# Affinities before projections, table entries by fours, and a deeper slot pipeline, in a normalised recurrent layer with a mixture of experts

### What is the reference?

```python
xn = layernorm(x)
# attention without a softmax, causal
q, k, v = xn @ Wq, xn @ Wk, xn @ Wv            # by heads; q and k divided by their norms per head
beta = sigmoid(xn @ Wb + bb)
scores = tril((q @ k.T) * beta_of_keys)
s = (scores @ v) @ Wo
# one expert per token
aff = xn @ centroids.T ; eid = argmax(aff)
alpha = sigmoid(sum(xn * centroids[eid]))
xln = layernorm(xn) * ln_g[eid] + ln_b[eid]
ffn = relu(xln @ w1[eid] + b1[eid]) @ w2[eid] + b2[eid]
g = silu(xn + alpha * ffn)
out = x + s * g
```

### What was edited?

The affinities get a matrix of their own (8 wide) and are computed for a group of tiles right after the turns; wide projections fill in between. Normalisation and places use the same four groups (4, 8, 12 and 8 tiles), and short VectorE work of other groups stands between dependent steps. Engines load table entries four at a time. SP issues w1 as well as rows, with rows six slots ahead. The w2 product comes two slots behind the hidden product, with more buffers of rows and xl. Four outer products, in four buffers, are made between writes of slots 24 to 33. TensorE runs six idle products before the first slot. In the attention the output product and the gated sum come four tiles behind (before: two), and the last tiles have PSUM banks of their own.

```diff
-RL = 12
+RL = 16
 RB = 3
+XB = 4
+AHEAD = 6
+LAG = 4
 RG = 8
+KB = 4
+OUTERS_FROM = 24
+AB = 6
 SEQS_HALF = SEQS // 2
 
-LAST = 3
-
-NORM_GROUPS = (slice(0, 2 * TPS), slice(2 * TPS, 4 * TPS), slice(4 * TPS, NT))
-PLACE_GROUPS = (slice(0, TPS), slice(TPS, 3 * TPS), slice(3 * TPS, 6 * TPS), slice(6 * TPS, NT))
+LAST = 1
+
+GROUPS = (slice(0, TPS), slice(TPS, 3 * TPS), slice(3 * TPS, 6 * TPS), slice(6 * TPS, NT))
...
-        xT = sb("xT", [D, TPS, P])
-        kv = sb("kv", [P, 2, KVW])
+        xT = sb("xT", [D, NT, P])
+        kv = sb("kv", [P, KB, KVW])
-        aT = sb("aT", [P, 2, P])
+        aT = sb("aT", [P, AB, P])
-        s_ps = bank[:, 7, 0:D]
+        s_ps = [bank[:, 7, 0:D]] * (NT - LAG + 1) + [bank[:, i, 0:D] for i in (4, 5, 0)]
+        aff_ps = [bank[:, 6 + i % 2, 0:E * c].rearrange("p (n e) -> p n e", e=E) for i, c in enumerate(counts)]
...
+        def four(table, s, engine, most):
+
+            ins, values = nc.values_load_multi_w_load_instructions(
+                table[0:1, s:s + 4], engines=[engine], min_val=0, max_val=most,
+                skip_runtime_bounds_check_because="the tables' values are counts of experts, and rows bounded by the last pad's")
+            return values
...
-            def load_rows(s):
+            def load_w1(s, e):
+                if s >= WR:
+                    sp.wait_ge(hT_ps_ok, s - WR + 1)
+                sp.dma_start(w1s[s % WR][:, :], w1[bass.ds(e, 1), :, :].rearrange("o d f -> d (o f)")).then_inc(w1_in[s % WR], 16)
+
+            def load_rows(s, r):
                 if s >= RL:
                     sp.wait_ge(gate_out[(s - RL) % RG], 16 * ((s - RL) // RG + 1))
-                r = sp.value_load(srow_i[0:1, s:s + 1], min_val=0, max_val=E * REGION - P)
                 sp.dma_start(rows[:, s % RL, :], table[bass.ds(r, P), :]).then_inc(rows_in[s % RL], 16)
 
             sp.wait_ge(tables_ok, 1)
@@ -223,13 +244,24 @@
             for e in range(E):
                 r = sp.value_load(pad_at_i[0:1, e:e + 1], min_val=e * REGION, max_val=e * REGION + TOKENS)
                 sp.dma_start(table[bass.ds(r, P), :], pad_rows[:, :]).then_inc(pad_in, 16)
+            experts = four(sexp_i, 0, mybir.EngineType.SP, E - 1)
             for s in range(WR):
-                e = sp.value_load(sexp_i[0:1, s:s + 1], min_val=0, max_val=E - 1)
-                sp.dma_start(w1s[s % WR][:, :], w1[bass.ds(e, 1), :, :].rearrange("o d f -> d (o f)")).then_inc(w1_first[s], 16)
+                load_w1(s, experts[s])
+            places = four(srow_i, 0, mybir.EngineType.SP, E * REGION - P)
             sp.wait_ge(pad_in, 16 * E)
             sp.wait_ge(scat_in, 16 * NT)
-            for s in range(SLOTS):
-                load_rows(s)
+            for s in range(WR + AHEAD):
+                if s % 4 == 0 and s:
+                    places = four(srow_i, s, mybir.EngineType.SP, E * REGION - P)
+                load_rows(s, places[s % 4])
+            for s in range(WR, SLOTS):
+                if s % 4 == 0:
+                    experts = four(sexp_i, s, mybir.EngineType.SP, E - 1)
+                load_w1(s, experts[s % 4])
+                if s + AHEAD < SLOTS:
+                    if (s + AHEAD) % 4 == 0:
+                        places = four(srow_i, s + AHEAD, mybir.EngineType.SP, E * REGION - P)
+                    load_rows(s + AHEAD, places[(s + AHEAD) % 4])
...
             def outer_product(n):
                 if n % TPS == 0:
                     pool.wait_ge(v_ok, n // TPS + 1)
-                if n >= 2:
-                    pool.wait_ge(pre_ok, n - 1)
+                if n >= KB:
+                    pool.wait_ge(pre_ok, n - KB + 1)
                 k3 = proj[:, n, CK:CK + D].rearrange("p (h d) -> p h d", d=DH)
                 v3 = proj[:, n, CV:CV + D].rearrange("p (h e) -> p h e", e=DH)
-                g.tensor_tensor(kv[:, n % 2, :].rearrange("p (h e d) -> p h e d", d=DH, h=H),
+                g.tensor_tensor(kv[:, n % KB, :].rearrange("p (h e d) -> p h e d", d=DH, h=H),
                                 k3.unsqueeze(2).to_broadcast([P, H, DH, DH]),
                                 v3.unsqueeze(3).to_broadcast([P, H, DH, DH]), ALU.mult).then_inc(kv_ok, 1)
 
@@ -295,28 +325,19 @@
                 g.indirect_dma_start(gates[:, :], bass.IndirectOffsetOnAxis(ap=rows[:, s % RL, RID:RID + 1].bitcast(I32), axis=0),
                                      gate[:, s % RG, :], None, bounds_check=TOKENS - 1,
                                      oob_is_err=False).then_inc(gate_out[s % RG], 16)
-            def load_w1(s):
-                e = pool.value_load(sexp_i[0:1, s:s + 1], min_val=0, max_val=E - 1)
-                pool.wait_ge(hT_ps_ok, s - WR + 1)
-                g.dma_start(w1s[s % WR][:, :], w1[bass.ds(e, 1), :, :].rearrange("o d f -> d (o f)")).then_inc(w1_in[s % WR], 16)
-
-            pool.wait_ge(tables_ok, 1)
-            load_w1(WR)
             for s in range(SLOTS):
-                if s + WR + 1 < SLOTS:
-                    load_w1(s + WR + 1)
                 write(s)
-                if s >= SLOTS - 2:
-                    outer_product(s - (SLOTS - 2))
+                if s >= OUTERS_FROM and s % 3 == 0 and (s - OUTERS_FROM) // 3 < KB:
+                    outer_product((s - OUTERS_FROM) // 3)
...
+            out_xT_till(GROUPS[0].stop)
+            out_proj_till(1)
+            gates_of_tokens(0)
+            rough_scales(1)
+            out_proj_till(3)
+            out_xT_till(GROUPS[1].stop)
+            out_proj_till(5)
+            gates_of_tokens(1)
+            rough_scales(2)
+            out_proj_till(9)
+            out_xT_till(GROUPS[2].stop)
+            rough_scales(3)
+            out_proj_till(11)
+            gates_of_tokens(2)
+            out_proj_till(15)
+            out_xT_till(GROUPS[3].stop)
+            out_proj_till(18)
+            gates_of_tokens(3)
+            out_proj_till(20)
+            act.wait_ge(pj_ok, TPS)
+            squares(0)
+            out_proj_till(24)
+            act.wait_ge(pj_ok, 2 * TPS)
+            squares(1)
+            out_proj_till(NT)
             act.wait_ge(pj_ok, NT)
-            squares(0)
-            squares(1)
-            gates_of_tokens(3)
             for b in range(2, SEQS_HALF):
                 squares(b)
             gates_of_keys(0)
-            rough_norms(0)
...
+            def affinities(i, n):
+                pe.wait_ge(xT_ok, n + 1)
+                if n == GROUPS[i].start and i >= 2:
+                    pe.wait_ge(pos_ok, i - 1)
+                t.matmul(aff_ps[i][:, n - GROUPS[i].start, :], xT[:, n, :], cent_T[:, :], start=True, stop=True).then_inc(aff_ok, 1)
+
             def project(n):
-                pe.wait_ge(xT_ok, n + 1)
                 if n >= 4:
                     pe.wait_ge(pj_ok, n - 3)
-                t.matmul(bank[:, n % 4, 0:PW], xT[:, n % TPS, :], wcat[:, :], start=True, stop=True).then_inc(pj_ps_ok, 1)
+                t.matmul(bank[:, n % 4, 0:PW], xT[:, n, :], wcat[:, :], start=True, stop=True).then_inc(pj_ps_ok, 1)
...
+            def turn_group(i):
+                group = GROUPS[i]
+                turn_xn(group.start)
+                turn_xn(group.start + 1)
+                for n in range(group.start, group.stop):
+                    if n + 2 < group.stop:
+                        turn_xn(n + 2)
+                    affinities(i, n)
...
+            turn_group(0)
+            pe.wait_ge(w_in, 64)
+            project_till(1)
+            ranks(0)
+            project_till(3)
+            turn_group(1)
+            project_till(6)
+            ranks(1)
+            project_till(9)
+            turn_group(2)
+            project_till(13)
+            ranks(2)
+            project_till(15)
+            turn_group(3)
+            project_till(19)
+            ranks(3)
+            project_till(NT)
...
             def output_product(n):
                 pe.wait_ge(aT_ok, n + 1)
-                if n:
+                if n and n < NT - LAG + 1:
                     pe.wait_ge(u_ok, n)
-                t.matmul(s_ps, aT[:, n % 2, :], wo_sb[:, :], start=True, stop=True).then_inc(s_ps_ok, 1)
+                t.matmul(s_ps[n], aT[:, n % AB, :], wo_sb[:, :], start=True, stop=True).then_inc(s_ps_ok, 1)
...
-                if n >= 2:
-                    output_product(n - 2)
+                if n >= LAG:
+                    output_product(n - LAG)
...
+            pe.wait_ge(bias_ok, 1)
+            pe.wait_ge(tables_ok, 1)
+            pe.wait_ge(pos_ok, len(GROUPS))
+            pe.wait_ge(scat_in, 16 * NT)
+            stay_awake(6)
             transpose_x(0)
             transpose_x(1)
-            pe.wait_ge(bias_ok, 1)
-            pe.wait_ge(pos_ok, len(PLACE_GROUPS))
-            e = expert_of(0)
-            for s in range(SLOTS + 1):
+            for s in range(SLOTS + 2):
                 if s < SLOTS:
                     hidden(s)
                 if s + 2 < SLOTS:
                     transpose_x(s + 2)
-                if s >= 1:
```

(194 more changed lines are left out.)

240 lines of the change are left out of this document (102 added, 138 removed).

### Where does the old version spend its time?

The page is one execution under the profiler, slowest core; times in us unless marked ns, Lnnn a source line. Parts: engine busy times, 40 slices in busy tenths (PEclk is TensorE's granted clock), DMA queues, the critical chain, the costliest instruction groups (busy, mean ns, idle before and its releaser), DMA issues.

```text
span 263.2 us, 5189 instructions
## 1 busy us (share of the span) xinstructions
PE 214.4 (81%) x1245; PEld 157.7 (60%) x1245; DVE 199.6 (76%) x453; ACT 98.6 (37%) x281; POOL 166.9 (63%) x183
## 2 busy tenths in 40 slices
PE   5978898500088998989999994999999999999962
PEld 5734456500078998989899992555555555555531
DVE  5988855968527888976566661799999999989992
ACT  1467786438236454545455430112111111111110
POOL 3006377777103777676777768878878888878820
PEclk9999999965559999999999999799999999999997
DMA  7892011124534667666666630650010001001011
GB/s 194 226 306 72 21 51 51 55 92 116 170 67 131 175 186 195 166 186 175 186 189 184 171 102 13 184 147 21 20 31 22 20 20 30 22 20 30 20 32 30
DMA packets 27580, 27.18 MB, mean 103 GB/s; under 512 B 3736, under 2 KB 22611, under 8 KB 27552
## 3 DMA queue, kind: packets, MB, share of 16 engines
q1 hardware_dynamic: 21808, 13.19, 18.6%
q0 software_dynamic: 5072, 13.43, 17.4%
q10 hardware_dynamic: 672, 0.23, 0.4%
HBM read 19.96 MB, written 7.34 MB: 104 GB/s over the span
## 4 chain that ended last, share of the span: by engine, by line
PE 41%; DVE 24%; issue 10%; DMA 9%; POOL 9%; ACT 2%; POOLq 2%; SPq 1%; DVEq 0%; ACTq 0%
PE bank L558 12%; PE bank L598 9%; DVE m L857 7%; PE bank L607 6%; DVE attn L864 6%; DMA w1s<-in_L_ffn_w 5%; POOL expert_rows L275 5%; PE bank L495 4%; PE bank L555 3%; DVE st L673 2%; DVE row L705 2%; PE bank L546 2%; DMA xin<-in_L_attn_x 2%; DMA expert_rows<-row,pos_i 2%; POOL kv L285 1%
## 5 line engine op out<-in xcount | busy, mean ns | idle before, releaser
L285 POOL TENSOR_TENSOR kv<-proj 128x1024 f32<-128x1024 f32 x32 | 62.4, 1951 | 15.7 <-PE bank L558 15.0
L558 PE MATMUL bank<-kv,tri 128*128 128x512 f32 x128 | 64.5, 606 | 3.3 <-POOL kv L285 3.2
L295 POOL DMA_INDIRECT token_gates<-gate,rows x39 | 39.7, 1018 | 23.9 <-issue 14.0
L275 POOL DMA_INDIRECT expert_rows<-row,pos_i x32 | 32.2, 1005 | 31.7 <-issue 31.7
L857 DVE TENSOR_TENSOR m<-bank,proj 128x1024 f32<-128x1024 f32 x32 | 39.1, 1221 | 10.9 <-PE bank L558 10.9
L598 PE MATMUL bank<-xlT,w1s 128*128 128x128 f32 x312 | 44.5, 288 | 2.4 <-DMA w1s<-in_L_ffn_w 1.8
L598 PEld LDWEIGHTS bank<-xlT,w1s 128*128 128x128 f32 x312 | 39.5, 198 | 5.6 <-issue 4.3
L607 PE MATMUL bank<-w_sb,hT 128*128 x312 | 42.4, 279 | 0.2 <-DVE hT L878 0.2
L878 DVE TENSOR_TENSOR hT<-bank,nb_sb 128x512 f32<-128x512 f32 x39 | 27.0, 692 | 20.0 <-PE bank L598 19.5
L864 DVE TENSOR_REDUCE attn<-m 128x128 f32<-128x1024 f32 x32 | 38.8, 1212 | 0.3
L607 PEld LDWEIGHTS bank<-w_sb,hT 128*128 128x128 f32 x312 | 38.0, 192 | 1.2 <-issue 0.4
(11 more groups left out here) (135 smaller groups left out, 294.2 us busy)
## 6 DMA issues: line engine op xcount, KB each, us to landing
w1s<-in_L_ffn_w POOLq DMA_DIRECT2D x35, 256.0 KB, 3.1
rows<-expert_rows SPq DMA_DIRECT2D x39, 65.5 KB, 2.7
xin<-in_L_attn_x SPq DMA_DIRECT2D x4, 512.0 KB, 6.3
row<-token_gates SPq DMA_DIRECT2D x8, 256.0 KB, 5.1
out_dram<-xin SPq DMA_DIRECT2D x32, 64.0 KB, 1.5
w1s<-in_L_ffn_w SPq DMA_DIRECT2D x4, 256.0 KB, 3.7
token_gates<-gate,rows POOLq DMA_INDIRECT x39, 2.6
expert_rows<-pad_rows SPq DMA_DIRECT2D x8, 65.5 KB, 2.3
```

What stands on the lines that cost most here:

```text
L275: g.indirect_dma_start(table[:, :], bass.IndirectOffsetOnAxis(ap=pos_i[:, n:n + 1], axis=0), row[:, n, :], None).then_inc(scat_in, 16)
L285: g.tensor_tensor(kv[:, n % 2, :].rearrange("p (h e d) -> p h e d", d=DH, h=H), k3.unsqueeze(2).to_broadcast([P, H, DH, DH]), v3.unsqueeze ...
L295: g.indirect_dma_start(gates[:, :], bass.IndirectOffsetOnAxis(ap=rows[:, s % RL, RID:RID + 1].bitcast(I32), axis=0), gate[:, s % RG, :], N ...
L558: return t.matmul(prefix[:, n % 2, half * BANK:(half + 1) * BANK], tri[:, :], kv[:, n % 2, half * BANK:(half + 1) * BANK], start=True, sto ...
```

### How long did it take before?

| engine | busy us | share of the span |
|---|---|---|
| TensorE, matmul | 214.4 | 81% |
| TensorE, weight load | 157.7 | 60% |
| VectorE | 199.6 | 76% |
| ScalarE | 98.6 | 37% |
| GpSimd | 166.9 | 63% |

### What was predicted before the run?

Three stretches were taken to set the end: GpSimd's scatters, the slots with TensorE nearly full, and the turn to the attention. 264.75 - 8.5 - 3 - 5 = 248.25, stated as 248 us, range 243.5 to 254.

### Faster or slower?

Run time went down by 4.7%.

The changed kernel took 252.72 us (median of 4 runs, 251.16 to 254.98) against 264.61 us before; the ratio is 0.9527, interval 0.9476 to 0.9578. The ratio leaves out the run of 254.98 us, in the slower of the two states that executions fall into; without it the median is 252.42 us. The profiled execution took 253.03 us, its span is 251.2 us at a mean granted clock of 0.947.

What follows compares the result with a forecast made beforehand.

Steps and rivals of the forecast that it cites:

- The start: GpSimd scatters before the first slot: first at about 15 us instead of 21.15, pauses some 2 us in all; 8.5 us less.
- The slots: First hidden product to end of last z: about 3 us back from slow first products and w1 waits; steady pace stays.
- The turn: From last z to first m: with four outer products ready, some 5 us of the wait go.
- The attention: Stage after the turn: its own pace unchanged, since the output product still waits for the previous tile's gated sum.
- The other side: w1 and rows share SP's queue: another 0.5 us per slot, 19.5 us over 39 slots, about 268 us; chance of slower 0.03.

### Why the time was right and two of its steps were not

**Main cause.** The gain sits in the slots, the stretch from the first hidden product to the end of the last z. They take 76.6 instead of 85.5 us, because TensorE no longer pauses between products: 1.90 us per slot instead of 2.07. Two parts of the change together are enough for it: w1, the expert's first weights, is issued by SP with table entries loaded by fours, and ScalarE makes xl, the normalised rows that TensorE turns, one slot earlier. With just these put into the kernel before (and 16 buffers of rows, which go with SP's order) it took 254.40 us instead of 264.29, with slots of 77.4 us.

xl earlier by itself is not enough: it gave 261.86 us. w1 on SP with single loads gave 269.76 us. w1 on SP by fours without xl earlier wasn't run, so that xl is needed is not shown. TensorE's own loads by fours and the second slot of lag are not needed: with either undone in the changed kernel the pace stayed at 1.90 us (253.68 and 251.82 us). In the kernel before, fours on TensorE alone still gave 261.34 us, with 0.39 us more in every fourth slot, which the steady slots of the changed kernel don't show. That a register load costs TensorE time only where its waits end just before it is needed would fit both, but is a reading and not shown.

The profiled execution of the kernel with just the two parts is 10.5 us shorter than that of the kernel before, and only 8.1 of these are the slots. 2.1 us more lie at the very end, where it has 2.0 us from VectorE's last instruction to the end of the span; the kernel before has 4.1 and the changed kernel 5.1 us there, most of it with every engine and every transfer at rest. Why is open. So the 1.7 us between 254.40 and 252.72 us understate what the rest of the change is worth.

**The start, forecast 8.5 us shorter: it gave little or nothing.** The first hidden product moved from 74.60 to 74.79 us. In four other kernels with the new start it began at 72.07 to 74.31 us, in four others with the old one at 73.92 to 74.59 us, so at most some 2.5 us were won. This is the step that failed: the prediction put the first scatter at about 15 us instead of 21.15, with some 2 us of pauses in all, and the rest followed. The first scatter came at 18.14 us and the pauses sum to 9.04 us. The trace shows what stood in front. The first normalised tile is written at 7.4 to 7.7 us, but TensorE runs its idle products until 10.9 us. VectorE, on its way to the places of the second and of the third group, waited once for ScalarE, which makes the root behind the eviction of projections in its order, and once for the ranks, which stand behind eight passes of projections on TensorE:

```profile
27.37 0.18 DVE L773 TENSOR_TENSOR tmp<-root 128x24 f32<-128x24 f32 x1 [1.98 <-ACT root L362]
...
40.42 0.32 DVE L861 TENSOR_TENSOR eq<-bank,oh 128x96 f32<-128x96 f32 x1 [1.96 <-PE bank L552]
```

And the wide projections put between the groups ran partly at the lower level of the clock. Here are twice the same eight passes, four projections of two passes each (L544), in the chain; the scatter in the last row belongs to the part that only GpSimd sets:

```profile
34.69 5.49 PE bank L544 x8
...
45.45 2.77 PE bank L544 x8
48.22 0.30 issue
48.53 0.97 POOL expert_rows L305
```

At 2.77 us they run at 2.4 GHz, at 5.49 us at 1.2 GHz. From 20 to 40 us the granted clock was 0.67, where it had been 1.00 in the kernel before (the last row):

```profile
0.00:20.00 20.00, 13.50 (x71) 11.08 (x72) 13.43 (x94) 6.36 (x23) 3.57 (x18) 0.99 0.88 242
20.00:40.00 20.00, 19.63 (x75) 13.37 (x75) 13.26 (x75) 10.11 (x35) 10.36 (x11) 0.67 0.14 47
...
20.00:40.00 20.00, 18.30 (x72) 9.77 (x71) 14.74 (x63) 15.88 (x52) 11.54 (x12) 1.00 0.14 46
```

Five kernels with this start show what the clock does to the first long pause: where the granted clock from 20 to 30 us was 0.83 twice, 0.71, 0.68 and 0.57, the pause was 5.88 and 5.80, 7.02, 6.85 and 7.32 us. So the lower clocks go with a pause that is 1 to 1.5 us longer, and even at 0.83 it is longer than the 4.27 us of the kernel before. Whether the order would pay at full clock throughout is not shown. The run without the idle products before the first turn brought the first scatter to 15.87 us, near the time that the forecast had, but no gain in time that can be told from noise. Its second group still waited 5.91 us.

**The slots, forecast 3 us shorter, with the steady pace unchanged "since the matmuls are the same": 8.9 us.** The step that failed is that a TensorE "nearly full" has no more to give. It was busy for 72.31 of 75 us, and a slot lasted 2.07 us where its 17 products and turns need 1.90; these 0.17 us times 39 are 6.6 us. The other 2.3 us are of the kind that the forecast's 3 us stood for, slow first products and single long steps. (It put the stage's excess over 39 even slots at 4.5 us; 85.5 less 80.7 is 4.8.)

**The turn, forecast 5 us shorter: 4.1 us** (from the end of the last z to the first m, 5.6 to 1.5 us). The mechanism is right: four outer products are ready when the attention begins. With them put back behind the slots the wait is 8.1 us and the kernel takes 257.37 us. What the forecast didn't have is the 1.6 us that they cost in the slots, where VectorE's xb waits for them (below).

**The attention, forecast unchanged: 97.5 to 98.3 us.** Its steady pace is the same, as the forecast said. From the first m to the last it takes 1.1 us less. But the last m starts 11.1 us before the end instead of 9.2 us: the lag of four tiles left 0.9 us more of work behind it, and another 1.0 us lies in the open stretch behind VectorE's last instruction. That instruction in the kernel before (span 263.2 us), in the changed one (251.2 us) and in the one with just the two parts (252.7 us):

```profile
258.80 0.29 DVE L914 TENSOR_TENSOR xin<-row,xin 128x128 f32<-128x128 f32 x1
...
245.79 0.29 DVE L1004 TENSOR_TENSOR xin<-row,xin 128x128 f32<-128x128 f32 x1
...
250.45 0.29 DVE L928 TENSOR_TENSOR xin<-row,xin 128x128 f32<-128x128 f32 x1
```

**The other side**, that each slot waits another 0.5 us for w1 and rows behind each other on SP, did not come. With loads by fours SP kept up with 1.90 us per slot; with single loads in the kernel before it needed 2.19 us per slot, and the kernel took 269.76 us.

So 252.72 us lies in the range of 243.5 to 254 by luck: the start was 8.7 us too hopeful, the slots 5.9 us too low, and the turn and the attention added 0.9 and 0.8 us. Together that is 4.5 us above the sum of 248.25 us. Had the slots given only the 3 us of the forecast, the time would have been about 258.6 us, outside the range.

### What carries over to other kernels?

TensorE at 96% busy (72.31 of 75 us) still hid 8% of each iteration here (0.17 of 2.07 us): take the iteration's length from start to start and compare it with the sum of its passes. Then look for waits that end just in time, on weights and on inputs, and give each a slot of slack; one alone may bring little until the other is gone, as xl earlier did here (261.86 us alone, 254.40 us with w1 on SP by fours). Moving DMA issues to another engine moves their table loads too: count issue plus load per iteration there first. And work behind a wait on an in-order queue (w1 behind a write here) inherits every slot of lag that is added in front of that wait.

### What was unexpected of the hardware?

VectorE's xb, which reads two tensors from SBUF, stops while GpSimd makes an outer product. The timelines of VectorE and of GpSimd in the changed kernel:

```profile
130.16 1.94 DVE L962 SCALAR_TENSOR_TENSOR xb<-b_bc,rows 128x128 f32<-128x128 f32 x1
...
132.87 0.34 DVE L962 SCALAR_TENSOR_TENSOR xb<-b_bc,rows 128x128 f32<-128x128 f32 x1
```

```profile
129.96 1.97 POOL L315 TENSOR_TENSOR kv<-proj 128x1024 f32<-128x1024 f32 x1
```

xb takes 1.94 us instead of 0.34 us and ends 0.17 us after the outer product. The fourth outer product, from 147.35 us, did this to the last xb (1.65 us), behind which the last z stood. Operations with one input in PSUM were not slowed: m, which reads PSUM and SBUF, took 1.22 us beside outer products. The Trainium skill, page "SBUF — State Buffer", section "SBUF: two separate sides", says that VectorE and GpSimd share one pair of ports under an exclusive lock, taken for a whole instruction, and that a VectorE operation with two SBUF inputs is blocked by a GpSimd operation that reads SBUF; by that rule both xb and m behave as this trace shows.

A table entry loaded singly costs SP about 0.57 us, an estimate: issues with one load between them stand 1.09 us apart, and the issues of w1 and rows with none between them 0.52 us. On TensorE a load of four showed as 0.39 us in every fourth slot of the kernel before, and as nothing in the steady slots of the changed one.
